# Gate-weighted second biases of a mixture-of-experts block: one bf16 product a tile in place of one float32 product

**Profiler page.** One profiled execution on the slowest core, in us unless ns is written; L12 is line 12 of the kernel. 1 busy time (PEld: TensorE's weight loads), 2 busy tenths in 40 slices (PEclk: granted clock), 3 DMA queues, 4 the chain that ended last, 5 costly groups with the idle time before them and its releaser, 6 DMA issues.

```text
span 374.2 us, 9639 instructions
## 1 busy us (share of the span) xinstructions
PE 334.8 (89%) x2568; PEld 300.5 (80%) x2568; DVE 255.6 (68%) x998; ACT 194.5 (52%) x548; POOL 213.9 (57%) x235
## 2 busy tenths in 40 slices
PE   5899799999999999898799999999988899999910
PEld 3568678888888989787689999999877799999800
DVE  5988986989898999665556766566533236666640
ACT  2125366556464646564346777777544456556500
POOL 2011146576767676755564788787677702767780
PEclk9999999999999999999999999999999999999965
DMA  5949985121221111112789999996545546554110
GB/s 146 301 128 314 323 240 187 56 93 56 85 84 60 62 60 62 60 62 74 211 254 287 299 305 301 286 288 173 162 139 168 165 123 153 177 172 127 37 36 7
DMA packets 47366, 59.14 MB, mean 158 GB/s; under 512 B 6042, under 2 KB 35188, under 8 KB 47316
## 3 DMA queue, kind: packets, MB, share of 16 engines
q1 hardware_dynamic: 40532, 41.53, 38.5%
q0 software_dynamic: 6416, 16.88, 12.8%
q10 hardware_dynamic: 368, 0.13, 0.1%
HBM read 36.95 MB, written 21.56 MB: 156 GB/s over the span
## 4 chain that ended last, share of the span: by engine, by line
PE 62%; DVE 14%; issue 8%; POOL 5%; DVEq 4%; ACT 4%; DMA 1%; POOLq 0%; ACTq 0%
PE bank L681 13%; PE bank L657 12%; PE bank L571 7%; PE bank L558 5%; PE bank L572 3%; PE bank L503 3%; PE bank L488 3%; PE bank L504 3%; PE bank L489 3%; PE bank L528 3%; DVEq L349 2%; POOL rstdb L769 2%; POOL out_dram L773 2%; DVE pay L1333 2%; PE bank L515 1%
## 5 line engine op out<-in xcount | busy, mean ns | idle before, releaser
L882 ACT ACTIVATE hid<-bank,wb 128x128 f32<-128x128 f32 x312 | 89.0, 368 | 47.7 <-PE bank L657 44.0
L657 PE MATMUL bank<-x1T,wb 128*128 128x128 f32 (+1 forms) x624 | 83.9, 277 | 4.7 <-issue 4.3
L681 PE MATMUL bank<-w2all,hid 128*128 x624 | 85.2, 279 | 1.9 <-DVE pay L1333 0.8
L753 POOL DMA_INDIRECT slot_rows<-pay,sidx x64 | 67.8, 1059 | 32.1 <-issue 16.2
L657 PEld LDWEIGHTS bank<-x1T,wb 128*128 128x128 f32 x624 | 75.8, 192 | 7.5 <-issue 7.5
L681 PEld LDWEIGHTS bank<-w2all,hid 128*128 128x128 f32 x624 | 75.8, 192 | 5.9 <-issue 5.3
L773 POOL DMA_INDIRECT out_dram<-pay x64 | 63.5, 992 | 19.3 <-issue 13.0
L1327 DVE SCALAR_TENSOR_TENSOR pay<-bank,pay 128x128 f32<-128x128 f32 (+1 forms) x78 | 27.2, 348 | 42.6 <-PE bank L681 41.0
L744 POOL TENSOR_TENSOR rstd<-ve,half 128x4 f32<-128x4 f32 x16 | 17.6, 1098 | 62.3 <-DVE nm L999 62.3
L571 PE MATMUL bank<-s,hsb 128*128 128x128 f32 x256 | 41.1, 283 | 2.9 <-ACT hsb L835 2.3
L1333 DVE SCALAR_TENSOR_TENSOR pay<-bank,pay 128x128 f32<-128x128 f32 (+1 forms) x78 | 26.5, 339 | 19.5 <-issue 14.4
(11 more groups left out here) (200 smaller groups left out, 550.5 us busy)
## 6 DMA issues: line engine op xcount, KB each, us to landing
wb<-pair_weights SPq DMA_DIRECT2D x64, 258.0 KB
pay<-slot_rows SPq DMA_DIRECT2D x37, 136.0 KB
xg<-in_L_attn_u_dram SPq DMA_DIRECT2D x16, 256.0 KB, 4.0
wb<-expert_weights SPq DMA_DIRECT2D x28, 129.0 KB
pair_weights<-wall SPq DMA_DIRECT2D x2, 903.0 KB, 8.7
pair_weights<-wall SPq DMA_DIRECT2D x2, 774.0 KB, 10.4
pair_weights<-wall SPq DMA_DIRECT2D x2, 645.0 KB, 9.0
pair_weights<-wall SPq DMA_DIRECT2D x2, 516.0 KB, 7.8
```

Of the source, the lines that this page charges most:

```text
L657: last = mm(ps_h[v][k][:, b * P:(b + 1) * P], wb[m % DW][:, k, b * P:(b + 1) * P], columns[k], start=True, stop=True)
L681: last = mm(ps_y[v][:, k * P:(k + 1) * P], hid[v][:, k, b, :], w, start=b == 0, stop=b == HB - 1)
L753: pool.indirect_dma_start(rows_d, bass.IndirectOffsetOnAxis(ap=sidx[:, t:t + 1], axis=0), row(t).bitcast(I32), None).then_inc(scattered if ...
L882: last = act.activation(hid[v][:, k, b, :], ps_h[v][k][:, b * P:(b + 1) * P], ACT.Gelu, bias=wb[m % DW][:, k, HID + b:HID + b + 1])
```

**Starting point.**

| what | value |
|---|---|
| median of 3 runs | 376.62 us (376.47 to 376.65) |
| the profiled execution | 376.03 us |
| its span in the trace | 374.2 us |
| TensorE busy | 334.8 us (89%) |
| VectorE busy | 255.6 us (68%) |
| ScalarE busy | 194.5 us (52%) |
| GpSimd busy | 213.9 us (57%) |
| 110 to 130 us: TensorE, VectorE, ScalarE, GpSimd busy | 20.00, 18.52, 11.42, 13.64 us |

**Task.**

```python
x = layernorm(x + attn(x))                       # a linear recurrence over 256 positions
logits = flat @ router_w + router_b              # flat = x as rows, 8192 x 128
weights = top-2 of softmax(logits), zero elsewhere        # 8192 x 8
shared = gelu(flat @ sw1 + sb1) @ sw2 + sb2
expert_out = einsum('teh,ehd->ted', gelu(flat @ rw1 + rb1), rw2) + rb2[None]
mixed = einsum('ted,te->td', expert_out, weights)
x = layernorm(x + shared + mixed)
```

**Modification.** Gates and biases are each written as a sum of three bf16 parts (high, middle, low). The nine products of parts are laid along the contraction: 81 rows, `w9T` (81 x 128 a tile, bf16) against `b2mix` (81 x 128, bf16), so that a tile's bias is one bf16 product. The biases are split once, by GpSimd. The gates are split for two groups at a time by ScalarE (high, middle) and GpSimd (rest, low). They are turned tile by tile, four bf16 transposes a group, into the PSUM bank of `ps_x1T`, and copied by ScalarE once a group in place of once in two groups. The zeroed table `rb9` is gone.

```diff
-        ps_w9T = ps_misc[0:PT * M9, PT * E + (PT + 1) * NB:PT * E + (PT + 1) * NB + P]
+        ps_w9T = ps_x1T[0:MIX, 0:GT // 2].bitcast(BF16)
...
-        w9T = [sb(f"w9T{i}", [PT * M9, P]) for i in range(2)]
+        w9rest = sb("w9rest", [P, PT, M9])
+        w9parts = sb("w9parts", [P, PT, PARTS, PARTS, M9], BF16)
+        w9T = [sb(f"w9T{i}", [MIX, GT], BF16) for i in range(2)]
...
@@ TensorE
-            def turned_weights(j):
-                pe.wait_ge(w9_sb, j + 1)
-                pe.wait_ge(rank_sb, j + 1)
-                pe.transpose(ps_w9T, w9[:, :, :].rearrange("p t e -> p (t e)"), ident).then_inc(w9T_ps, 1)
+            def turned_weights(g):
+                pe.wait_ge(w9_low, g // 2 + 1)
+                pe.wait_ge(x1T_sb, min(g + LAG - 2, NG))
+                for t in range(TPG):
+                    parts = w9parts[:, g % 2 * TPG + t, :, :, :].rearrange("p a b e -> p (a b e)")
+                    last = pe.transpose(ps_w9T[:, t * P:(t + 1) * P], parts, identb[:, :])
+                last.then_inc(w9T_ps, 1)
...
             def shared_second(v):
...
                     for b in range(HB):
                         mm(o, hsb[v % 2][:, b, t * P:(t + 1) * P], s2[:, b, :], start=b == 0, stop=False)
-                    last = mm(o, w9T[j % 2][:, :], rb9[:, v % 4 * 2 + t, :], start=False, stop=True)
+                    if v % 2 == 0 and t == 0:
+                        pe.wait_ge(w9T_sb, g + 1)
+                    at = (v % 2 * 2 + t) * P
+                    last = mm(o, w9T[g % 2][:, at:at + P], b2mix[:, :], start=False, stop=True)
...
                 if s is not None:
-                    if s % 2 == 0:
-                        turned_weights(s // 2)
                     if table_of is not None:
                         counts(table_of)
                     shared_first(2 * s + 1)
+                    turned_weights(s)
                     shared_second(2 * s)
...
@@ GpSimd
-            pool.memset(rb9[:, :, :], 0.0).then_inc(set_pool, 1)
...
+            def bias_parts():
...                      (8 operations on at most 128 x 384 elements, once)
+            def weight_rest(j):
+                pool.wait_ge(w9_high, j + 1)
+                reused(pool, w9_low, j)
+                pool.tensor_tensor(w9rest[:, :, :], w9[:, :, :], w9parts[:, :, 0, 0, :], ALU.subtract).then_inc(w9_rest, 1)
+            def weight_low(j):
+                pool.wait_ge(w9_mid, j + 1)
+                pool.tensor_tensor(w9parts[:, :, 2, :, :], w9rest[:, :, :].unsqueeze(2).to_broadcast([P, PT, PARTS, M9]),
+                                   w9parts[:, :, 1, :, :], ALU.subtract).then_inc(w9_low, 1)
...
             for i in STEPS:
+                if i % 2 == 0 and group(i, LAG) is not None:
+                    weight_low((i - LAG) // 2)
                 if group(i, LAG + 1) is not None:
                     scatter(i - LAG - 1)
                 if group(i, 1) is not None:
                     inverse_root(i - 1)
+                if i == LAG - 1:
+                    bias_parts()
+                if i % 2 and group(i, 5) is not None:
+                    weight_rest((i - 5) // 2)
                 if group(i, -1) is not None and i + 1 >= FRONT:
                     skipped(i + 1)
...
@@ ScalarE
-            def weight_columns(j):
-                act.wait_ge(w9T_ps, j + 1)
-                reused(act, sy_ps, 4 * (j - 1))
-                act.copy(w9T[j % 2][:, :], ps_w9T).then_inc(w9T_sb, 1)
+            def weight_columns(g):
+                act.wait_ge(w9T_ps, g + 1)
+                reused(act, sy_ps, 2 * (g - 1))
+                act.copy(w9T[g % 2][:, :], ps_w9T).then_inc(w9T_sb, 1)
+            per_part = [P, PT, PARTS, M9]
+            def weight_high(j):
+                act.wait_ge(w9_sb, j + 1)
+                reused(act, w9T_ps, 2 * j)
+                act.copy(w9parts[:, :, 0, :, :], w9[:, :, :].unsqueeze(2).to_broadcast(per_part)).then_inc(w9_high, 1)
+            def weight_mid(j):
+                act.wait_ge(w9_rest, j + 1)
+                act.copy(w9parts[:, :, 1, :, :], w9rest[:, :, :].unsqueeze(2).to_broadcast(per_part)).then_inc(w9_mid, 1)
...
                 if s is not None:
-                    if s % 2 == 0:
-                        weight_columns(s // 2)
+                    weight_columns(s)
                     shared_hidden(2 * s + 1)
+                if i % 2 and group(i, 5) is not None:
+                    weight_high((i - 5) // 2)
                 if group(i, 1) is not None:
                     normalise(i - 1)
+                if i % 2 and group(i, 5) is not None:
+                    weight_mid((i - 5) // 2)
                 if group(i, 2) is not None:
                     row_columns(i - 2)
```

More of the change, by code:

```diff
@@ L64 @@
 M9 = E + 1
+PARTS = 3
+MIX = PARTS * PARTS * M9
 EPS = 1e-5
@@ L107 @@
 SLOTS_TURN, EXTRAS_TURN, TABLE_TURN = 1, 4, 7
-BASES, MAPS, SMALL, BIG = 2, 2, 7,  2 + 2 * E + 2 * PT
+BASES, MAPS, SMALL, BIG = 2, 2, 7,  2 + 2 * E + 2 * PARTS * PARTS
 def shape_constants():
@@ L148, in shape_constants @@
              "from_basis": from_basis, "from_turned": from_turned}
-    routing = {"before": np.triu(np.ones((P, P)), 1),
+    part = np.zeros((P, PARTS))
+    part[:MIX] = np.tile(np.repeat(np.eye(PARTS), M9, axis=0), (PARTS, 1))
+    routing = {"part": part, "before": np.triu(np.ones((P, P)), 1),
                "key": np.tile(key, (P, 1)), "codes": np.tile(codes, (P, 1)), "start": np.tile(start, (P, 1)),
@@ L222, in build @@
         b1r = sb("b1r", [(E + 1) * HB, P])
-        rb9 = sb("rb9", [PT * M9, PT, P])
+        b2s = sb("b2s", [MIX, P])
+        b2rest = sb("b2rest", [MIX, P])
+        b2parts = sb("b2parts", [MIX, PARTS, P], BF16)
+        b2own = sb("b2own", [MIX, PARTS, P], BF16)
+        b2sum = sb("b2sum", [MIX, P], BF16)
+        b2mix = sb("b2mix", [MIX, P], BF16)
+        identb = sb("identb", [P, P], BF16)
         xg = [sb(f"xg{i}", [P, TPG, P]) for i in range(4)]
@@ L298, in build @@
             sem(n) for n in ("lg_ps", "lg_sb", "lgs_sb", "ex_sb", "route", "bins_sb", "w9_sb", "w9T_ps", "w9T_sb", "meta_sb"))
+        w9_high, w9_rest, w9_mid, w9_low, b2_sb = (sem(n) for n in ("w9_high", "w9_rest", "w9_mid", "w9_low", "b2_sb"))
         rank_ps, rank_sb, hrank_sb, slots_sb, slot_sb = (
@@ L401, in _ @@
                 big.append((w2all[:, e, :, :], rw2[e].rearrange("(b h) d -> h b d", b=HB)))
-            assert len(big) + 2 * PT == BIG
+            assert len(big) + 2 * PARTS * PARTS == BIG
             for dst, src in big:
                 sp.dma_start(dst, src).then_inc(w_in, 16)
[L405 to L408, removed]
+            for t in range(0, MIX, M9):
+                sp.dma_start(b2s[t:t + E, :], rb2).then_inc(w_in, 16)
+                sp.dma_start(b2s[t + E:t + M9, :], sb2.rearrange("(o d) -> o d", o=1)).then_inc(w_in, 16)
             sp.wait_ge(w_in, BIG * 16)
@@ L513, in turned_rows @@
                 reused(pe, x1T_sb, g)
+                reused(pe, w9T_sb, g + 2 - LAG + 1)
                 for t in range(TPG):
@@ L524, in logits @@
                 else:
-                    reused(pe, w9T_sb, g // 2)
+                    reused(pe, rank_sb, g // 2)
                 for t in range(TPG):
@@ L562, in shared_second @@
             def shared_second(v):
-                g, j = v // 2, v // 4
+                g = v // 2
                 pe.wait_ge(sh_sb, v + 1)
-                pe.wait_ge(w9T_sb, j + 1)
+                if v == 0:
+                    pe.wait_ge(b2_sb, 7)
                 if v % 2 == 0:
@@ L731, in skipped @@
                     pool.wait_ge(small_in, SMALL * 16)
+                    pool.wait_ge(set_pool, 2)
+                    pool.tensor_scalar(skip[:, :], dfree[:, :], 1.0, None, ALU.add).then_inc(set_pool, 1)
                     pool.wait_ge(set_pool, 3)
-                    pool.tensor_scalar(skip[:, :], dfree[:, :], 1.0, None, ALU.add).then_inc(set_pool, 1)
-                    pool.wait_ge(set_pool, 4)
                 pool.tensor_tensor(pay[:, g * TPG:(g + 1) * TPG, S_AT:S_AT + P], xg[g % 4][:, :, :],
@@ L742, in inverse_root @@
                 if g == 0:
-                    pool.wait_ge(set_pool, 3)
+                    pool.wait_ge(set_pool, 2)
                 pool.tensor_tensor(rstd[v][:, :], ve[v][:, :], half[:, :], ALU.pow).then_inc(pow_sb, 1)
@@ L746, in inverse_root @@
                 pool.tensor_tensor(nbias[v][:, :], nm[v][:, :], rstd[v][:, :], ALU.mult).then_inc(rstd_sb, 1)
+            def bias_parts():
+                TT = pool.tensor_tensor
+                own = routing("part", MIX).unsqueeze(2).to_broadcast([MIX, PARTS, P])
+                pool.wait_ge(w_in, BIG * 16)
+                pool.wait_ge(bases_in, BASES * 16)
+                pool.wait_ge(small_in, SMALL * 16)
+                pool.tensor_copy(identb[:, :], ident)
+                pool.tensor_copy(b2parts[:, 0, :], b2s[:, :]).then_inc(b2_sb, 1)
+                pool.wait_ge(b2_sb, 1)
```

(15 more changed lines are left out.)

**Outcome.** New time over old: 1.028, so slower.

The changed kernel takes 386.66 us (386.30 to 388.92) against 376.63 us: the ratio is 1.028, with a 95% interval of 1.0239 to 1.0320 (it is taken over the runs; the quotient of the two medians is 1.0266). That is 10.0 us slower, and outside the forecast range. The profiled execution took 387.01 us, with a span of 385.2 us.

What follows compares the result with a forecast made beforehand. From about 54 to 150 us the chain of waits was taken as almost all TensorE. Savings there, mostly spent on waits, plus losses at start and drain were summed to +0.8 us: 377.4 us, between 373.8 and 380.0 us.

Steps and rivals of the forecast that it cites:

- TensorE's own work falls by 7.8 us: Whole kernel: 64 float32 bias products (14.1 us) and eight transposes (0.9 us) go, 128 bf16 operations (7.2 us) come.
- TensorE waits 0.35 us in each step for ScalarE's copy of the gate columns: Every step: ScalarE's 0.56 us copy outlasts TensorE's two float32 products of 0.45 us; with handovers, 0.35 us stall.
- In the loop gain and loss nearly cancel, with a few tenths gained: Loop: two steps save 1.0 us of TensorE work and lose 0.95 us; five pairs gain a few tenths.
- The biases are split just before their first reader, at 0 to 1 us: Start: GpSimd's splitting of the biases should end just before its first reader, costing 0 to 1 us.
- The drain loses near 1.5 us, by copies on ScalarE's path: Last six steps: copies on ScalarE's path cost about 0.8 us a step against 0.5 us saved, near 1.5 us lost.

**Why the prediction was wrong.**

The prediction was 377.4 us, slightly slower; the changed kernel took 386.66 us. The direction was right and the size was not, and the range of up to 380.0 us missed it. The terms of the sum also don't add up to its +0.8 us: a few tenths gained in the loop, near 1.5 us lost in the last six steps and 0 to 1 us at the start make about 1.2 to 2.3 us, which is still far from 10.

The main cause of the measured outcome: the splitting of the gates into three parts passes from ScalarE to GpSimd, back to ScalarE and back to GpSimd, and each piece stands in its engine's program ahead of work that TensorE waits for. With the middle and low parts left out, and everything else of the change kept, the kernel took 380.09 us (four executions at 377.4 to 378.2, six at 380.0 to 380.5), so 6.6 of the 10.0 us, or more, hang on that ring: in part as waiting, in part as products at half clock behind the waiting. Point by point:

- *TensorE's own work falls by 7.8 us.* Too high. A bf16 product takes 0.06 us, as forecast, but the four float32 products behind it take 0.50 us instead of 0.45. The bias product so saves about 0.11 us, not 0.16, and 64 of them about 3.5 us less than counted.
- *TensorE waits 0.35 us in each step for ScalarE's copy of the gate columns.* Right: 0.38 us.
- *In the loop gain and loss nearly cancel, with a few tenths gained.* Near, and in part by luck: two steps went from 20.17 to 20.29 us, and eight steps lost 0.46 us. By the measured sizes two steps save about 0.55 us of TensorE's work, not 1.0, and lose about 0.65, not 0.95 (estimates from the 0.11 us of a bias product, the 0.056 us of a transpose and the 20.29 us); both terms were too high by a like amount.
- *The biases are split just before their first reader, at 0 to 1 us.* This step failed. The split table was indeed ready at 53.2 us, and in the kernel before its first reader came at 55.5 us. But I followed only TensorE's wait for that table, and not what stood behind the splitting in GpSimd's program: the first gates' subtraction, for which ScalarE's middle copy waited 3.3 us with the first Gelu behind it. With TensorE's waits filled by dummy products, so at full clock, the start cost 3.25 us, and with the middle and low parts left out 0.68 us. With the subtraction put ahead of the splitting the start lost 2.16 us instead of 4.30.
- *The drain loses near 1.5 us, by copies on ScalarE's path.* The place was right and the size too small: 2.51 us at full clock, 6.24 us in fact. The largest part is one step, 12.72 us instead of 7.86 (10.0 at full clock); ahead of it GpSimd's row stores and the root of a norm had waited for ScalarE's middle copy, 1.75 us. With the parts left out in the last three pairs alone the drain fell from 59.77 to 56.25 us and the kernel to 383.46 us.
- *Not foreseen at all: TensorE's clock.* In 17.1 us of the profiled span, ahead of the kernel's end, the granted clock was 0.50 (1.2 GHz); ahead of its four stretches TensorE had waited 2.0 us (a wait that the kernel before has too), 2.3 us, then 0.9, 0.2 and 1.3 us close together, and 1.05 us. With 166 dummy products in these and neighbouring waits the granted clock stayed at 1.00 to the last part of the kernel and the kernel took 383.43 us, 3.2 us less. The Trainium skill, "TensorE: Matmul & The Clock Gate", section "What's actually happening", says that the clock depends on how busy TensorE has been recently; this case's rows agree for the later three stretches, and leave the first open. By these runs the waits and the work at full clock cost 7.0 us (383.43 against 376.46) and the half clock 3 us more. The first of these figures holds what the dummy products themselves may have delayed.

That ScalarE can't pass by a waiting copy is seen in its rows, where the Gelu follows the copy; the Trainium skill, "TensorE: Matmul & The Clock Gate", section "Architectural detail: the array is 16× 32×32, not 1× 128×128", calls ScalarE's queue strictly first in, first out, and the trace agrees: the 3.33 us wait of the copy is also the delay of the Gelu, to 0.4 us.

What stays open. The first half clock, at 47.1 us, stands behind an idle time of TensorE of 2.0 us (44.1 to 46.1 us) that the kernel before has too, at the same moment and with the same instructions around it, yet its trace shows full clock there. So the idle time alone doesn't explain this fall. The two traces differ earlier: two products at 11.69 us took 0.49 us in the kernel before, and the same two took 0.80 us at 11.46 us in the changed kernel, though the granted clock is written as 1.00 there in both. All four traces of kernels with the change and without dummy products have the slow pair near 11.5 us and a fall at 47 to 48 us. The trace with dummy products has the fast pair (0.49 us at 11.38 us) and no fall, like the kernel before. So it doesn't show, for this first fall, that filling the idle time is what removed it. For the half clock as a whole the four executions with dummy products speak, all at a mean granted clock of 0.979 or more. How long the idle time was doesn't settle it either: the changed kernel sat idle for 1.75 us at 157.4 us and the granted clock stayed at 1.00 until 170.1 us. Nor do the runs tell the work of the part operations from the waits between them.

**What to carry to other kernels.**

When a change hands small pieces back and forth between engines, price what stands behind each piece in each engine's program, not only the last reader: in order engines turn a wait of a side chain into a wait of the main chain, and the places to look at are the start and the drain of a pipeline, where the slack of the steady loop is missing. In a kernel bound by TensorE, waits of 1 to 2 us that come anew can also be followed by several us at half clock, so look at the granted clock in slices first when a result is far worse than the sum. A product that takes a quarter of the time (0.06 us instead of 0.22) can save less than the rest: here the four products behind it took 0.50 us instead of 0.45, and half of 0.22 us was saved.

**What the runs showed of the hardware that was not expected.**

- The clock fell behind short waits: in the changed kernel the longest idle time of TensorE ahead of a fall was 2.3 us, and once there was no more than 1.05 us (182.6 to 183.6 us); an idle time of 1.75 us at 157.4 us had no fall behind it. TensorE was busy all through each stretch at half clock.
- Useless products made a kernel faster: with 166 more of them the same kernel went from 386.66 to 383.43 us.
- One kernel, with the parts of the gates left out, ran at 377.4 to 378.2 us four times and at 380.0 to 380.5 us six times, and the mean granted clock told the two apart (0.974 to 0.977, and 0.967 to 0.969).
